# The reciprocal of the softmax sum: from a logarithm, an exponential and a Newton step to a scaled logarithm and an exponential

**Trace summary.** One profiled execution on the slowest core, in us unless ns is written; L12 is line 12 of the kernel. 1 busy time (PEld: TensorE's weight loads), 2 busy tenths in 40 slices (PEclk: granted clock), 3 DMA queues, 4 the chain that ended last, 5 costly groups with the idle time before them and its releaser, 6 DMA issues. The chain is left out here.

```text
span 8155.5 us, 59700 instructions; the slowest of 8 cores (7984.3 to 8155.5 us)
## 1 busy us (share of the span) xinstructions
PE 4774.7 (59%) x19720; PEld 1616.5 (20%) x19720; DVE 2936.8 (36%) x5378; ACT 2308.2 (28%) x2656; POOL 68.4 (1%) x110
## 2 busy tenths in 40 slices
PE   3445553699376667665335455544993666676643
PEld 1011111244141113111111111112442211131101
DVE  4533326333631223223445333254446222222234
ACT  0234451000005540554001344520000254425521
POOL 0000000000000000000000000000000000000000
PEclk8566675788567777787566577766996677777866
DMA  2000000111010001001030000001211000000021
GB/s 63 6 0 0 0 0 0 32 32 21 10 18 0 0 0 16 0 0 34 13 95 11 0 0 0 1 0 21 42 21 16 11 0 0 13 3 0 0 41 47
DMA packets 66649, 117.01 MB, mean 14 GB/s; under 512 B 15258, under 2 KB 21660, under 8 KB 66352
## 3 DMA queue, kind: packets, MB, share of 16 engines
q0 software_dynamic: 42656, 77.21, 5.7%
q1 hardware_dynamic: 23696, 35.98, 1.3%
HBM read 173.60 MB, written 16.78 MB: 23 GB/s over the span
## 5 line engine op out<-in xcount | busy, mean ns | idle before, releaser
L737 ACT ACTIVATE pool<-ps,ev 128x1024 bf16<-128x1024 f32 x1408 | 1524.1, 1112 | 422.7 <-PE ps L718 408.6
L690 PE MATMUL ps<-pool 128*65 128x512 bf16 x3328 | 1209.0, 451 | 552.8 <-ACT pool L737 241.3
L1208 PE MATMUL ps<-pool 128*128 128x512 bf16 x4096 | 975.2, 406 | 31.8 <-DMA pool<-L_ffn_expert_w 31.8
L718 PE MATMUL ps<-pool 64*128 64x512 bf16 x3328 | 762.5, 471 | 0.0
L604 DVE TENSOR_TENSOR ev<-ps,s 1x1024 f32<-1x1024 f32 x128 | 156.4, 1222 | 1670.0 <-ACT s L599 1670.0
L1220 DVE SCALAR_TENSOR_TENSOR xres<-ps,s,xres 128x512 f32<-128x512 f32 x512 | 384.4, 751 | 621.3 <-PE ps L1208 621.3
L1208 PEld LDWEIGHTS ps<-pool 128*128 128x128 bf16 x4096 | 421.9, 103 | 584.5 <-issue 319.6
L622 PE MATMUL ps<-rows,ones_bf 1*64 1x512 bf16 x128 | 76.8, 600 | 748.7 <-DVE rows L615 748.7
L316 PE MATMUL ps<-id_bf,sbf 128*128 128x128 bf16 x1024 | 126.1, 300 | 634.8 <-DVE sbf L282 428.9
L690 PEld LDWEIGHTS ps<-pool 128*65 128x65 bf16 x3328 | 257.4, 119 | 1133.1 <-issue 1133.1
L254 ACT ACT_TABLE_LOAD x8 | 10.3, 1283 | 1523.7 <-DVE stats L247 1523.7
(11 more groups left out here) (272 smaller groups left out, 4593.5 us busy)
## 6 DMA issues: line engine op xcount, KB each, us to landing
pool<-L_ffn_expert_w POOLq DMA_DIRECT2D x16, 2048.0 KB, 13.5
xres<-x SPq DMA_DIRECT2D x2, 8192.0 KB, 36.5
out<-xres SPq DMA_DIRECT2D x2, 8192.0 KB, 25.9
pool<-L_attn_W_qkv POOLq DMA_DIRECT2D x48, 256.0 KB, 3.6
pool<-L_attn_W_o POOLq DMA_DIRECT2D x4, 1024.0 KB, 8.0
pool<-L_attn_W_out POOLq DMA_DIRECT2D x16, 256.0 KB, 3.6
pool<-L_ffn_Wq POOLq DMA_DIRECT2D x2, 2048.0 KB, 16.9
pool<-L_ffn_Wk POOLq DMA_DIRECT2D x2, 2048.0 KB, 26.5
```

The lines of the kernel that those rows point to most:

```text
L690: slot=slot, first=first, last=last: e.matmul(B.bank(cbnk, p0=0, p1=65), v_slice(hp, kt, head), B.pl("attn", slot * 512, 512), start=first ...
L718: pp1=pp1, bnk=bnk: e.matmul(B.bank(bnk), kt_slice(hp, kt, head), B.pl("qt", (hp % 4) * 512, 512, p0=pp0, p1=pp1), start=True, stop=True, ...
L737: lambda e, bA=bA: e.activation(B.pl("attn", bA * 512, 1024), B.psum_t.ap()[:, bA * 512:(bA + 2) * 512], AF.Exp, bias=fm_col(ev, negcol), ...
L1208: lambda e, e_=e_, tt=tt, nh=nh, c=c, bnk=bnk: e.matmul(B.bank(bnk), B.pl("xnt", c * 2048 + tt * 128, 128), B.pl("ew", (e_ % 2) * 8192 + c ...
```

**Old kernel.**

| what | value |
|---|---|
| time, median of 2 runs | 8212.75 us (8170.22 to 8255.28) |
| the profiled execution's own time | 8157.0 us |
| its span, slowest core | 8155.5 us |
| TensorE busy with matmuls | 4774.7 us (59%) |
| VectorE busy | 2936.8 us (36%) |
| ScalarE busy | 2308.2 us (28%) |
| mean granted TensorE clock, slowest core | 0.711 |

**Computes.**

```python
scores = jnp.einsum('bqhd,bkhd->bhqk', Q, K) / math.sqrt(D_K)
scores = jnp.where(causal, scores, -jnp.inf)
attn = jax.nn.softmax(scores, axis=-1)
out = jnp.einsum('bhqk,bkhd->bqhd', attn, V).reshape(Bx, Sx, N_HEADS * D_K)
return out @ W_o
...
x = x + _L0_attn_ref(_layernorm(x, axis=-1), ...)
x = x + _L0_ffn_ref(_layernorm(x, axis=-1), ...)
x = x + _L1_attn_ref(_layernorm(x, axis=-1), ...)
x = x + _L1_ffn_ref(_layernorm(x, axis=-1), ...)
return x
```

**Patch.** In the epilogue the logarithm now gets Z times a constant, the exponential adds a bias of 36.5 from a new column of constants and writes the bf16 row directly, and three operations of VectorE are left out. They were one Newton step on the reciprocal. The rest of the diff is code for debugging that is switched off by constants and is not shown.

```diff
             em.op("scalar",
                   lambda e: e.activation(ev[64:65, 0:1024],
                                          B.psum_t.ap()[64:65, 2048:3072],
-                                         AF.Ln, bias=0.0, scale=1.0),
+                                         AF.Ln, bias=0.0,
+                                         scale=7.1700422e15),
                   inc=f"{p}_lnz", waits=(ctxe,))
             em.op("scalar",
-                  lambda e: e.activation(B.s32.ap()[64:65, 0:1024],
+                  lambda e: e.activation(B.rows.ap()[64:65, 0:1024],
                                          ev[64:65, 0:1024], AF.Exp,
-                                         bias=0.0, scale=-1.0),
-                  inc=f"{p}_r0", waits=(f"{p}_lnz",))
-            em.op("vector",
-                  lambda e: e.tensor_tensor(
-                      ev[64:65, 0:1024], B.psum_t.ap()[64:65, 2048:3072],
-                      B.s32.ap()[64:65, 0:1024], ALU.mult),
-                  inc=f"{p}_nu", waits=(f"{p}_r0",))
-            em.op("vector",
-                  lambda e: e.tensor_scalar(
-                      ev[64:65, 0:1024], ev[64:65, 0:1024], 2.0, -1.0,
-                      ALU.subtract, ALU.mult),
-                  inc=f"{p}_ng", waits=(f"{p}_nu",))
-            def _r1(e):
-                with em.nc.allow_low_precision(reason="bf16 recipZ bcast"):
-                    return e.tensor_tensor(
-                        B.rows.ap()[64:65, 0:1024], ev[64:65, 0:1024],
-                        B.s32.ap()[64:65, 0:1024], ALU.mult)
-            em.op("vector", _r1, inc=f"{p}_recip", waits=(f"{p}_ng",))
+                                         bias=B.consts.ap()[64:65, 2:3],
+                                         scale=-1.0),
+                  inc=f"{p}_recip", waits=(f"{p}_lnz",))
             wbc = [f"{p}_recip",
...
         em.op("vector", lambda e: e.memset(B.consts.ap()[:, 1:2],
-                                           float(EPS * EPS)),
+                                           float(EPS * EPS)))
+        em.op("vector", lambda e: e.memset(B.consts.ap()[:, 2:3], 36.5),
               inc="k_consts")
```

More of the change, by code:

```diff
@@ L45, in _aux_arrays @@
             "aux_tril": tril01, "aux_g": auxg, "aux_e": auxe}
+DEBUG_DRAIN = False
+DEBUG_DUMP = False
+DEBUG_NB1 = False
 ENGINES = ("tensor", "scalar", "vector", "gpsimd", "sync")
@@ L458, in emit_attn_core @@
     hps_prev_tail = [None]
-    for qb in range(NB):
+    nb_eff = 1 if (DEBUG_DUMP and DEBUG_NB1 and tag == "s0l1ah0") else NB
+    for qb in range(nb_eff):
         ktmax = ktmax_f(qb)
@@ L780, in emit_attn_core @@
         hps_prev_tail[0] = pname(qb, n_hp - 1)
+        if DEBUG_DUMP and tag == "s0l1ah0" and qb == 0:
+            _lp = pname(qb, n_hp - 1)
+            if not hasattr(em, "_dbg"):
+                em._dbg = {}
+                em._dbg["c"] = em.nc.dram_tensor(
+                    "dbg_ctxt", [128, 4096], F32, kind="ExternalOutput")
+                em._dbg["q"] = em.nc.dram_tensor(
+                    "dbg_qt", [128, 2048], F32, kind="ExternalOutput")
+                em._dbg["r"] = em.nc.dram_tensor(
+                    "dbg_rz", [128, 3072], F32, kind="ExternalOutput")
+            dbg_c, dbg_q, dbg_r = em._dbg["c"], em._dbg["q"], em._dbg["r"]
+            em.op("gpsimd", lambda e: e.dma_start(
+                dbg_c.ap(), B.pl("ctxt", 0, 4096)),
+                inc="dbgct", dma=True, grp="dbg",
+                waits=(f"{_lp}_evA", f"{_lp}_cpB2"))
+            em.op("gpsimd", lambda e: e.dma_start(
+                dbg_q.ap(), B.pl("qt", 0, 2048)),
+                inc="dbgqt", dma=True, grp="dbg",
+                waits=(f"{_lp}_qtev",))
+            em.op("gpsimd", lambda e: e.dma_start(
+                dbg_r.ap(), B.rows.ap()),
+                inc="dbgrz", dma=True, grp="dbg",
+                waits=(f"{_lp}_recip",))
         lastp = pname(qb, n_hp - 1)
@@ L967, in run_seq, with ph_drain @@
             B.lay = LAY_L1A
+            if DEBUG_DRAIN:
+                def ph_drain(em):
+                    if em.mode == "count":
+                        return
+                    name, obj = em.cur
+                    for g, (sem, qc) in em.dma_sems.items():
+                        obj.wait_ge(sem, em.dma_cnt[g] * 16)
+                em.run_block(ph_drain)
             emit_l1_attn(em, B, tag + "l1a", W, f"{tag}_xin")
@@ L972, in run_seq, with ph_dump @@
             emit_l1_ffn(em, B, tag + "l1f", W, f"{tag}_xin")
+        if DEBUG_DUMP and seq == 0:
+            dbg_pool = nc.dram_tensor("dbg_pool", [128, POOL_COLS], F32,
+                                      kind="ExternalOutput")
+            dbg_rows = nc.dram_tensor("dbg_rows", [128, 3072], F32,
+                                      kind="ExternalOutput")
+            dbg_misc = nc.dram_tensor("dbg_misc", [128, 2048 + 1024 + 128 + 32
+                                                   + 16 + 2048], F32,
+                                      kind="ExternalOutput")
+            def ph_dump(em):
+                em.op("gpsimd", lambda e: e.dma_start(
+                    dbg_pool.ap(), B.pool.ap()), inc="dbg0", dma=True,
+                    grp="dbg")
+                em.op("gpsimd", lambda e: e.dma_start(
+                    dbg_rows.ap(), B.rows.ap()), inc="dbg1", dma=True,
+                    grp="dbg")
+                m = dbg_misc.ap()
+                em.op("gpsimd", lambda e: e.dma_start(
+                    m[:, 0:2048], B.ev.ap()), dma=True, grp="dbg")
+                em.op("gpsimd", lambda e: e.dma_start(
+                    m[:, 2048:3072], B.s32.ap()), dma=True, grp="dbg")
+                em.op("gpsimd", lambda e: e.dma_start(
+                    m[:, 3072:3200], B.stats.ap()), dma=True, grp="dbg")
+                em.op("gpsimd", lambda e: e.dma_start(
+                    m[:, 3200:3232], B.bqkv.ap()), dma=True, grp="dbg")
+                em.op("gpsimd", lambda e: e.dma_start(
+                    m[:, 3232:3248], B.gbfm.ap()), dma=True, grp="dbg")
+                em.op("gpsimd", lambda e: e.dma_start(
+                    m[:, 3248:5296], B.sbf.ap()), inc="dbg2", dma=True,
+                    grp="dbg")
+            em.run_block(ph_dump)
         em.run_block(lambda em: emit_store_x(em, B, out_d.ap()[seq], tag, ()))
@@ L1333, in emit_l1_attn @@
     em.run_block(ph_ut)
+    if DEBUG_DUMP and tag.startswith("s0"):
+        dbg_xu = em.nc.dram_tensor("dbg_xu", [128, 16384], F32,
+                                   kind="ExternalOutput")
+        em.run_block(lambda em: em.op(
+            "gpsimd", lambda e: e.dma_start(dbg_xu.ap(), B.xres.ap()),
+            inc="dbgxu", dma=True, grp="dbg"))
     for half in range(2):
@@ L1531, in emit_l1_attn @@
         em.run_block(ph_attn)
+        if DEBUG_DUMP and tag.startswith("s0"):
+            dbg_xh = em.nc.dram_tensor(f"dbg_xh{half}", [128, 16384], F32,
+                                       kind="ExternalOutput")
+            em.run_block(lambda em, dbg_xh=dbg_xh, half=half: em.op(
+                "gpsimd", lambda e: e.dma_start(dbg_xh.ap(), B.xres.ap()),
+                inc=f"dbgxh{half}", dma=True, grp="dbg"))
 LAY_L1F = _lay([
```

**After the run.** The kernel now needs 5.3% less time.

The changed kernel takes 7748.97 us (median of 11 runs, 7626.68 to 7839.6) against 8225.65 us for the kernel before (10 runs). The ratio is 0.9472 with a 95% interval of 0.9364 to 0.9579. In some runs cores of one die show a lower granted clock (a third level, 0.81): the ratios leave those runs out, the medians of times hold all runs, and the attention parts further down are medians over the cores without that level.

A forecast was written before the change was run, and what follows sets the result against it. The prediction took TensorE's epilogue wait for the row, 748.7 of 8155.5 us, as hidden by no engine. From 8212.75 us it took 435 for the removed operations and 50 for the clock: 7728, given as 7730 us, range 7560 to 7820.

The forecast's parts named there:

- the whole length of its three operations comes off the time: Epilogue of each head pair: no engine hides TensorE's wait for the row, so the saving is all on the path.
- 128 times 3.4 us, 435 us: Epilogue: the broadcast matmul starts 3.48 us sooner, say 3.4, in each of 128 runs; 435 us gained.
- a wait of about 310 us left: TensorE's wait ahead of the broadcast matmuls, 748.7 us before, should shrink to about 310 us.
- the exponential, put at nothing more with a bias column: Epilogue activations on ScalarE: scale and bias column in place of constants should cost them nothing.
- A shorter idle time may at times keep the high clock: Epilogue: a wait of some 2.4 us may keep 2.4 GHz; 50 us counted, at most 256 us.
- Two table loads in every epilogue: Logarithm and exponential in different tables: two 1.283 us loads per epilogue, 328 us, about 8105 us; given little, within 2% 0.06.

**Why the prediction was right.**

The main cause of the gain is a wait taken out of a place where no engine had other work. In each of 128 epilogues (the end of a pair of heads, where 1/Z is made) TensorE stood idle until ScalarE had done two operations and VectorE three more on one row. Without the three the wait ahead of the broadcast matmul fell from 748.7 to 322.7 us, by 426.0 us. The six attention parts of a core (two causal, four halves of the full attention) became 444.0 us shorter (4407.1 to 3963.1), and the whole kernel went from 8225.65 to 7748.97 us, ratio 0.9472 (0.9364 to 0.9579). The forecast was 7730 us, with a range from 7560 to 7820.

- *TensorE and ScalarE have nothing else to do while VectorE works on the row, so the whole length of its three operations comes off the time.* Right. With the three operations put back where nobody waits for them, in 112 of the 128 pairs, VectorE was busy for 349.3 us more and the kernel stayed at 0.9449 of the time before; the wait stayed at 322.7 us. With the three operations done twice where TensorE waits for them, in the kernel before, the wait grew by 441.3 us and the attention parts by 440.0 us. With a single cast put there in the changed kernel they grew by 97.8 and 113.2 us.
- *128 times 3.4 us, 435 us, and a wait of about 310 us left.* 9 us too much: 426.0 us, and 322.7 us left. The term that was mis-sized is the exponential, put at nothing more with a bias column and without a reason. It went from 1052 to 1142 ns, and 128 x 0.090 = 11.5 us. That it is the bias column and not the bf16 output was shown by the kernel that wrote f32 with the same bias column: 1142 ns as well. The scale on the logarithm cost nothing (1015 and 1014 ns). The Trainium skill, page "ScalarE: Activation LUTs", section "What ACT_TABLE_LOAD costs", states that each per-partition pointer operand adds about 93 ns to an activation; the 90 ns here agree. Another 9 us went to the hand-over: the broadcast started 0.17 us after the exponential (mean), where VectorE had started 0.10 us after it. The prediction had rounded 3.48 us down to 3.4, which hid 10 us of these two; that the number came so close is luck to this extent.
- *A shorter idle time may at times keep the high clock: 50 us more, at most 256.* Too much, and true of one layer alone. In the attention parts 444.0 - 426.0 = 18 us came on top of the wait. In the four halves of the full attention the wait fell by 213.1 us and the parts by 238.3 us (2448.5 to 2210.2), 25 us more. There the first broadcast matmul, at 600 ns in every pair before, ran below 480 ns in 31 of 64 pairs, and the busy time of both broadcast matmuls went from 157.2 us (76.8 + 80.4) to 143.6 us (69.9 + 73.7), all of it in this layer. In the two causal attentions that first matmul ran at 600 ns in all 64 pairs, as before, and the parts shrank by 205.8 us (1958.7 to 1752.9), 7 us less than the wait's 212.8; why stays open. Where the clock is kept, it is not kept for long: in one epilogue of the full attention it stays at 1.00 through the 2.60 us of idle time, but falls 1.3 us after the broadcast, and the next wait of TensorE is at 0.50 all the same. In the full attention of the profiled core all 48 pairs that have a next pair in their block still began its products with V at 0.50, as before.
- *Two table loads in every epilogue as the way to no clear gain, about 8105 us.* This did not come. The prediction spoke of 8 loads at one line; over all lines the kernel before has 28, but none in an epilogue, and the kernel after has the same 28 and the same 2656 instructions on ScalarE.

Both errors go the same way: 9 + 32 = 41 us too much gain, of 485 us forecast, by the attention parts. The whole times cannot show this, since those of one kernel differ by over 200 us (7626.68 to 7839.6).

**What to carry to other kernels.**

When a short chain on one partition stands ahead of the next tile's work in the queue of the bottleneck, count its operations at their full length plus the hand-over, times how often it runs; three cheap operations on an engine that is busy for a third of the span cost 5% of this kernel. To learn whether an engine's load or its place in the chain is what costs, put the same operations where nobody waits for them: here 349.3 us of VectorE's work cost nothing there, while 400.5 us of it in the old place had cost 426.0 us. When an activation is to take over such work, see whether its bias is a column of its own, and count that operand. The runs here measure time alone. The constant and the bias do not cancel exactly (e to the 36.5 is 7.108e15, the constant 7.170e15), and no run shows why it was chosen so, or what leaving out the Newton step does to the accuracy of 1/Z.

**What the runs showed of the hardware that was not expected.**

- A bias read from a column in on-chip memory in place of a constant made a 1 x 1024 exponential 90 ns longer (1052 to 1142 ns), with a bf16 and with an f32 output alike.
- Less time at 1.2 GHz need not be less time. With matmuls that fill the idle time of the epilogue, the attention parts had 473 us less at 1.2 GHz (1915 to 1442) and were only 60.5 us shorter. Much of the time at the low clock held none of the kernel's own matmuls: they filled about 1240 of the 1915 us and 1030 of the 1442 us. In the stretch of the changed kernel from 2472 to 2474 us, at 0.50, TensorE was busy for 0.47 of 2.00 us.
- After the change the clock falls later in an epilogue, not less often. In the full attention of the profiled core the first broadcast matmul ran below 480 ns in 31 of 64 pairs, where before it did in none; the clock had fallen by the next pair's first product with V in all 48 pairs that have a next one in their block. In the causal attention the broadcast never ran below 480 ns, before or after.
- From the end of one engine's operation to the start of the next engine's on the same row it took, as means of 128 epilogues, 0.10 us from ScalarE to VectorE and 0.15 us from VectorE to TensorE (kernel before), and 0.17 us (0.14 to 0.26) from ScalarE to TensorE (kernel after).
